# Holding TensorE's turning of tiles 9 to 20 until later loads have landed, in a feature-interaction kernel

**Profiler page.** How to read it: one execution, slowest core, us unless ns; L and a number is a source line. 1 busy time by engine, 2 the same in 40 slices (tenths; PEclk the granted TensorE clock), 3 DMA queues, 4 the chain that set the end, 5 groups by cost and what they waited for, 6 DMA issues and landing times.

```text
span 1166.4 us, 81616 instructions
## 1 busy us (share of the span) xinstructions
PE 763.7 (65%) x36096; PEld 723.1 (62%) x36096; DVE 366.6 (31%) x513; ACT 343.6 (29%) x641; POOL 498.8 (43%) x3334
## 2 busy tenths in 40 slices
PE   4477777667666676666666766766666666666670
PEld 4466676656665666566656666666666666665660
DVE  1133333333323332323232333323333233323330
ACT  2133333323322332233223322322233223322330
POOL 1255555444444444444444434444454344444441
PEclk8799999998999989999999999989999899999996
DMA  9989999999999999999999999999999999999953
GB/s 388 419 334 409 415 420 418 425 425 422 422 419 422 425 420 424 423 424 420 423 420 412 410 401 408 404 402 410 413 405 397 410 401 412 402 405 402 405 230 148
DMA packets 41018, 466.44 MB, mean 400 GB/s; under 512 B 6144, under 2 KB 6144, under 8 KB 8192
## 3 DMA queue, kind: packets, MB, share of 16 engines
q1 hardware_dynamic: 36864, 457.52, 94.9%
q0 software_dynamic: 4096, 8.40, 2.0%
HBM read 226.49 MB, written 247.79 MB: 407 GB/s over the span
## 4 chain that ended last, share of the span: by engine, by line
DMA 55%; PE 16%; SPq 14%; issue 5%; POOL 4%; ACT 2%; DVE 1%; POOLq 0%; DVEq 0%
DMA row_buf<-sparse_dram 55%; SPq L108 11%; PE turned_ps L141 9%; PE gram_ps L154 7%; POOL row_buf L243 4%; SPq L104 3%; ACT emb_t L216 2%; DVE gram_rows L191 1%; POOL out_dram L245 0%; SPq L107 0%; POOLq L245 0%; POOLq L240 0%; POOLq L53 0%; SPq L103 0%; DVEq L189 0%
## 5 line engine op out<-in xcount | busy, mean ns | idle before, releaser
L243 POOL COPY row_buf<-gram_rows 128x25 f32<-128x25 f32 (+24 forms) x3200 | 438.9, 194 | 641.8 <-DVE gram_rows L191 641.8
L141 PE MATMUL turned_ps<-ident,row_buf 128*128 128x128 f32 x3328 | 456.2, 302 | 221.4 <-DMA row_buf<-sparse_dram 196.4
L216 ACT COPY emb_t<-turned_ps 128x384 f32<-128x384 f32 (+1 forms) x640 | 342.3, 552 | 791.9 <-PE turned_ps L141 782.8
L141 PEld LDWEIGHTS turned_ps<-ident,row_buf 128*128 128x128 f32 x3328 | 425.9, 157 | 234.2 <-issue 234.2
L154 PEld LDWEIGHTS gram_ps<-emb_t 128*32 128x32 f32 x32768 | 297.3, 109 | 182.0 <-issue 181.8
L154 PE MATMUL gram_ps<-emb_t 128*32 128x25 f32 x32768 | 307.5, 192 | 154.2 <-ACT emb_t L216 134.8
L185 DVE COPY emb_t<-turned_ps 128x384 f32<-128x384 f32 (+1 forms) x384 | 235.7, 635 | 331.1 <-PE turned_ps L141 319.2
L191 DVE STREAM_TRANSPOSE gram_rows<-gram_ps 128x800 f32<-128x800 f32 x128 | 130.2, 1017 | 441.2 <-PE gram_ps L154 441.2
L245 POOL DMA_DIRECT2D out_dram<-dense_dram x128 | 67.2, 525 | 2.0 <-issue 2.0
L216 ACT ACT_TABLE_LOAD x1 | 1.3, 1283 | 1.1 <-PEq L262 1.1
L202 DVE MEMSET emb_t<- 128x768 f32 x1 | 0.7, 698 | 1.5 <-PEq L262 1.5
## 6 DMA issues: line engine op xcount, KB each, us to landing
out_dram<-row_buf SPq DMA_DIRECT2D x128, 1826.5 KB, 45.5
row_buf<-sparse_dram SPq DMA_DIRECT2D x128, 1664.0 KB, 45.6
out_dram<-dense_dram POOLq DMA_DIRECT2D x128, 64.0 KB
```

The lines of the kernel that those rows point to most:

```text
L141: last = nc.tensor.transpose(at, row_buf[:, u, f * D:(f + 1) * D], ident[:, :])
L216: nc.scalar.copy(dst, src).then_inc(gathered[c % TBANKS], 1)
L243: last = nc.gpsimd.tensor_copy(row_buf[:, u, at:at + NL - f], gram_rows[u % 2][:, f, f + 1:NF])
```

**Timings so far.**

| | before |
|---|---|
| time, median of 3 runs | 1167.35 us (1167.08 to 1171.14) |
| profiled execution: time, span | 1167.95 us, 1166.4 us |
| busy: PE, PEld, POOL, DVE, ACT | 65%, 62%, 43%, 31%, 29% of the span |
| DMA packets on the queue of loads and stores | 94.9% of 16 engines' span |
| moved over DMA | 466.44 MB, 400 GB/s in the mean |
| a load, a store: size, median from issue to landing | 1664.0 KB, 45.6 us; 1826.5 KB, 45.5 us |

**Task.**

```python
emb = sparse_features.reshape(B, 26, 128)
gram = jnp.einsum('bfd,bgd->bfg', emb, emb)
interactions = gram[:, _IU, _JU]          # upper triangle, 325 pairs
return jnp.concatenate([sparse_features, interactions, dense_features], axis=1)
```

**Modification.** Before it turns a tile, TensorE also waits for one more load, for twelve tiles only. Tiles 9, 10 and 11 wait for the loads of tiles 13, 14 and 15; tiles 12, 13 and 14 for 15, 16 and 17; tiles 15, 16 and 17 for 17, 18 and 19; tiles 18, 19 and 20 for 19, 20 and 21. The condition is a branch that TensorE evaluates in every turn in the loop.

```diff
 SLOTS = 12
 AHEAD = 7
 QUARTET = 4
+
+
+FOLLOW = 9
+LEAD = 4
+STEP = 3
...
                 tile = g * SLOTS + u
                 pe.wait_ge(loaded[u], 16 * (g + 1))
+
+                follow = FOLLOW + (u - FOLLOW) % SLOTS
+                later = follow + max(0, LEAD - (follow - FOLLOW) // STEP)
+                if later > follow and not (isinstance(g, int) and g != follow // SLOTS):
+                    with pe.If(g == follow // SLOTS):
+                        pe.wait_ge(loaded[later % SLOTS], 16 * (later // SLOTS + 1))
                 for c in range(CHUNKS):
```

**Forecast.** The prediction took the DMA engines to bound the kernel where the change acts; 0 to +3 us from thin DMA, less a possible gain from a thinner queue, gave a forecast of 1167.5 us, within 1151 to 1175 us.

**After the run.** The kernel needs nearly the same time, 0.50% more.

| | time, us (median) | before on the same chip, us | ratio, 95% interval |
|---|---|---|---|
| the change | 1173.74 (1172.68 to 1174.90, 6 runs) | 1168.74 (6 runs) | 1.0050 (1.0041 to 1.0060) |

The change makes the kernel 5.0 us slower, just at the bound of half a per cent.

What follows compares the result with a forecast made beforehand.

Steps and rivals of the forecast that it cites:

- The hold: Tiles 9 to 20: delays turns without removing work; tile 9 turned at 102 us, 5 us later than before.
- tile 11 some 10 us late: Load 15, issued at 101.66 us, lands by about 122 us (20.4 us), against a turn near 112 us.
- 1 to 3 us of thin DMA: Around 110 to 125 us: queued transfers cover about 15 us, so most of the hold falls while DMA works.
- The later nine holds: Holds after tiles 9 to 11: hardly bite, since stores and loads behind the held tiles shift along.
- The branch: TensorE, every tile: the added branch costs a fraction of a microsecond, hidden behind transfers except in the first tiles.
- hidden: After the first tiles: the branch's time on TensorE disappears behind the DMA transfers.
- the sum of 0 to 3 us: Whole kernel: 0 to +3 us, less what a thinner queue may gain; steady state and end as before.
- the exception: First tiles: the only place where the branch's cost is not hidden behind the transfers; no size given.
- TensorE runs ahead of the DMA: Around tile 9, turned at 97.29 us: its data has long been there and only issue gaps precede it.
- The other side: Shifted order holds 423 GB/s to the end, saving 17 us, giving 1150 us; faster by over 0.5%: chance 0.32.

**Why the prediction was right on the hold and wrong on the branch.**

The main cause of the 5.0 us is the branch that TensorE evaluates in every turn. With the branch alone and nothing held the kernel took 1172.16 us against 1167.34 (+4.8 us, ratio 1.0041); with two branches, 1182.93 against 1167.82 (+15.1 us). The hold alone, by constant waits without a branch, took 1169.66 against 1168.12 (+1.5 us). The two ratios add up to 1.0057, within the interval of the change (1.0041 to 1.0060). The kernel before against itself gave 1.0004.

- **The hold: right in delay and in cost, not in place.** The prediction put tile 9's turn at 102 us and tile 11 some 10 us late; they came at 101.27 us and 7 us late, since the load that tile 11 waits for landed in 16.8 us (102.29 to 119.06 us) and not in 20.4. It reckoned 1 to 3 us of thin DMA around 110 to 125 us; the hold alone cost 1.5 us. Where the thin stretch falls differs: with the hold alone, 310 GB/s stand from 110 to 120 us, as forecast; after the change, 378 GB/s from 140 to 150 us against 414 before, some 20 us later than forecast. Why it moved is not shown. The later nine holds were forecast to bite hardly, and with only the first three kept (and the branch) the kernel took 1173.32 us against 1167.34 (ratio 1.0053), as with all twelve (1.0050).
- **The branch: this is the step that failed.** The prediction said that it costs "a fraction of a microsecond per tile, hidden behind the transfers except in the first tiles", and gave it nothing in the sum of 0 to 3 us. The first half is measured: 0.26 us a turn (7.72 against 7.46 us from turn to turn). The Trainium skill (Advanced Engine Details and Errata, Control Flow Timing) gives about 108 ns for a compare-and-branch and 51 ns for an unconditional one; the trace shows more than both together, 0.26 us for the whole added condition, and of which instructions that consists is not shown. What was wrong is "hidden", and leaving the exception without a price. Behind it stands the prediction's reading that TensorE runs ahead of the DMA around tile 9. The trace before says the opposite: from 80 to 250 us 18 turns began after TensorE's own issue and 4 after a landing, so the loads were ahead and TensorE set its own pace.
- **The first tiles: the exception has a price of about 1 us.** Behind the first 12 loads and until the load of tile 12, which follows the store of tile 5, only stores are issued, at TensorE's pace, and the queue runs empty. One hold of tile 4, with no branch, turned it 8.0 us later and made the kernel 8.0 us longer, with transfers at 10 GB/s from 70 to 80 us. So what TensorE loses there is lost at the end. The five turns ahead of that load, at 0.26 us, come to an estimated 1.3 us. From the start of the products of tile 1 to that load, with four of these turns between, the traces with one branch took 39.0 to 39.2 us. Of the traces without a branch and without the early hold three took 38.2 us, and the first trace of before 38.8 us, with a turn of tile 2 of 3.60 us instead of 3.05. That is 0.9 us for four branches. The first pair of traces hides it (312 GB/s from 60 to 80 us before and after), for that slow turn and because that execution of before waited 14.1 us for TensorE's own issue ahead of the products of tile 1, and the one after 13.5 us. With two branches, 4.5 us are missing from 60 to 100 us.
- **The later tiles: not hidden either, and only partly explained.** With two branches 6.1 of the 16.7 us by which the traced execution is longer are lost from 400 to 560 us, where the rate falls to 409 and 403 GB/s while the kernel before still moves 422. With more branches more turns start late by TensorE's own control flow instead of by a landing, from 250 to 1080 us: 2 and 3 in two traces of before, 9 to 14 in the four with one branch, 35 with two. With one branch the early fall isn't clear in a single trace: from 480 to 560 us the trace with the branch alone moved 422 GB/s, that with the branch ahead of the wait 414. Over all traces the mean points the same way. From 400 to 720 us the five without a branch moved 414 to 419 GB/s (mean 416.6), the four with one 411 to 416 (mean 413.0); the difference is worth an estimated 2.7 us. So of the 4.8 us of one branch about 1 us, in the first tiles, has a place and a cause; most of the rest seems to be lost when the rate falls earlier. Why a longer turn brings that fall forward is not shown, and no run separates the time to evaluate a branch from the longer loop code that it brings. The cause isn't the 0.26 us between a landing and its turn: with the branch moved ahead of the wait that gap was back at 0.14 us and the kernel still took 1171.81 against 1167.82 us.
- **The other side did not come.** That the shifted order might keep 423 GB/s to the end was the strongest case for a faster kernel; after the change the rate was 408 GB/s from 800 to 1000 us, as before the change within 1%. The rate's fall comes at different times in two traces of the same kernel (418 and 408 GB/s from 560 to 640 us), so its exact start in one trace is no sign of the change.

The measured 1173.74 us lie within the range given, 1151 to 1175 us, near its upper end, because the range was wide and not because the sum was right: +5.0 us lie outside the 0 to 3 us of the sum.

**What to carry to other kernels.**

Price a branch in an inner loop as time of its engine in every pass, and look for the stretch where that engine sets the pace, even if the DMA engines are full in nearly all of the run: here it is the stretch up to 80 us, where one branch cost about 1 us of its 4.8. That the DMA engines are full elsewhere did not hide the rest. A wait that is needed once can often be a wait for a constant count, which is free of branches since counts only grow. Before a difference of half a per cent is read from a pair of traces, trace the old kernel twice: here two traces of it differ by 34 GB/s from 60 to 80 us and by 10 from 560 to 640 us.

**What the runs showed of the hardware.**

- After a hold TensorE ran slower: the turn of tile 9 took 4.38 us after 4.13 us of waiting, against 3.05 us before, with a granted clock of 0.83 in the mean of 100 to 110 us, part of it at the lower level of 1.2 GHz (1.00, the level of 2.4 GHz, before); so did the turn of tile 4 after 9.46 us of waiting, 4.78 us, and with the hold alone that of tile 9 after 7.08 us, 5.58 us.
- Two traces of the same kernel differ in when the transfer rate falls from 422 to about 405 GB/s: mostly after 640 us in the first, after 560 us in the second, at a DMA share of 1.00 to 1.01.
- The cost of a branch in every turn was not proportional: one gave 4.8 us, two gave 15.1 us.
